# Post-norm attention and ternary-weight gated FFN on eight cores: projection order, turned maxima, block copies, row sums and the last weight chunks rearranged

**Trace summary.** One profiled execution on the slowest core, in us unless ns is written; L12 is line 12 of the kernel. 1 busy time (PEld: TensorE's weight loads), 2 busy tenths in 40 slices (PEclk: granted clock), 3 DMA queues, 4 the chain that ended last, 5 costly groups with the idle time before them and its releaser, 6 DMA issues.

```text
span 1807.3 us, 23575 instructions; the slowest of 8 cores (1796.9 to 1807.3 us)
## 1 busy us (share of the span) xinstructions
PE 1735.4 (96%) x7844; PEld 876.8 (49%) x7844; DVE 1092.8 (60%) x1916; ACT 450.0 (25%) x594; POOL 195.8 (11%) x212
## 2 busy tenths in 40 slices
PE   5899999999789999999999999999999999999997
PEld 4666666665334444444444444444444444444443
DVE  1387766674675556566666666655556666666642
ACT  1266676776311111111111111111111111111110
POOL 1000098304610000000000000000000000000000
PEclk9999999999989999999999999999999999999999
DMA  9878877867632223222222322222232222222112
GB/s 305 265 227 257 261 234 254 256 235 228 192 71 53 53 56 68 69 54 53 53 54 63 54 58 53 53 53 53 66 67 62 53 53 53 65 53 59 41 36 59
DMA packets 204885, 196.56 MB, mean 109 GB/s; under 512 B 170336, under 2 KB 170336, under 8 KB 203744
## 3 DMA queue, kind: packets, MB, share of 16 engines
q1 hardware_dynamic: 202896, 176.71, 35.9%
q0 software_dynamic: 1872, 18.35, 3.2%
HBM read 136.32 MB, written 16.78 MB: 85 GB/s over the span
## 4 chain that ended last, share of the span: by engine, by line
PE 86%; DVE 7%; issue 3%; DMA 3%; ACT 1%; POOL 1%; DVEq 0%; SPq 0%; POOLq 0%; ACTq 0%
PE ps_y L881 24%; PE ps_a L904 21%; PE ps_a L897 21%; PE ps_y L824 3%; PE ps_m L736 3%; PE ps_y L828 3%; PE ps_a L845 3%; PE ps_a L847 3%; DMA xts<-xT 1%; DVE h L566 1%; DVE mpar L441 1%; PE ps_m L766 1%; PE ps_a L790 1%; PE ps_a L799 1%; PE ps_a L806 1%
## 5 line engine op out<-in xcount | busy, mean ns | idle before, releaser
L897 PE MATMUL ps_a<-wg,xq 128*128 128x512 fp8e4 x2048 | 488.3, 382 | 11.6 <-DMA xq<-xf 10.4
L904 PE MATMUL ps_a<-wu,xq 128*128 128x512 fp8e4 x2048 | 487.3, 381 | 5.8 <-DVE h L566 5.2
L717 ACT ACTIVATE sg<-ps_a,sgu 128x512 f32<-128x512 f32 x256 | 176.5, 690 | 1109.5 <-PE ps_a L897 1100.6
L881 PE MATMUL ps_y<-wd,hqT 128*128 128x512 fp8e4 x2048 | 447.2, 379 | 3.5 <-DVE xb L552 3.5
L566 DVE TENSOR_TENSOR h<-sg,ps_a 128x512 f32<-128x512 f32 x256 | 175.3, 685 | 415.4 <-PE ps_a L904 405.0
L897 PEld LDWEIGHTS ps_a<-wg,xq 128*128 128x128 f16 x2048 | 198.3, 98 | 257.5 <-issue 26.0
L904 PEld LDWEIGHTS ps_a<-wu,xq 128*128 128x128 f16 x2048 | 200.1, 98 | 253.6 <-issue 21.5
L881 PEld LDWEIGHTS ps_y<-wd,hqT 128*128 128x128 f16 x2048 | 200.3, 98 | 245.5 <-issue 4.4
L441 DVE TENSOR_REDUCE mpar<-ps_m 128x1 f32<-128x512 f32 x256 | 171.5, 688 | 114.1 <-PE ps_m L736 111.1
L569 DVE TENSOR_REDUCE hmx<-h 128x1 f32<-128x512 f32 x256 | 175.7, 686 | 26.4
L365 POOL TENSOR_TENSOR rst<-vep,mhalf 128x1 f32<-128x1 f32 x64 | 35.1, 548 | 1345.5 <-DVE vep L499 1345.5
(11 more groups left out here) (84 smaller groups left out, 985.4 us busy)
## 6 DMA issues: line engine op xcount, KB each, us to landing
wst<-wgT SPq DMA_DIRECT2D x64, 512.0 KB, 6.2
wst<-wuT SPq DMA_DIRECT2D x64, 512.0 KB, 5.1
wst<-wdT SPq DMA_DIRECT2D x64, 512.0 KB, 5.7
xb<-x SPq DMA_DIRECT2D x32, 512.0 KB, 3.8
out<-xb SPq DMA_DIRECT2D x32, 512.0 KB, 2.7
xts<-xT POOLq DMA_DIRECT2D x7, 2048.0 KB, 21.2
xts<-xT POOLq DMA_DIRECT2D x4, 512.0 KB, 12.9
wqkv<-w_qkv POOLq DMA_DIRECT2D x1, 1536.0 KB, 10.6
```

The lines of the kernel that those rows point to most:

```text
L717: s.activation(sg[:, k % 2, :], ps_a[:, k % 2, :], ACTF.Silu, bias=0.0, scale=sgu[:, t % 4, 0:1]).then_inc(sm["sil"], 1)
L881: i = pe.matmul(ps_y[:, hf_, :], hqT[:, t % 2, oc, :], wd8[:, oc, hf_ * 512:(hf_ + 1) * 512], start=(oc == 0), stop=(oc == NOC - 1))
L897: i = pe.matmul(ps_a[:, k % 2, :], xq[:, t % 2, ic, :], wg8[:, ic, ob * 512:(ob + 1) * 512], start=(ic == 0), stop=(ic == NHC - 1))
L904: i = pe.matmul(ps_a[:, 2 + k % 2, :], xq[:, t % 2, ic, :], wu8[:, ic, ob * 512:(ob + 1) * 512], start=(ic == 0), stop=(ic == NHC - 1))
```

**Old kernel.**

| what | value |
|---|---|
| time, median of 3 runs | 1810.44 us (1808.28 to 1886.22) |
| profiled execution | 1808.82 us |
| its span, slowest core | 1807.3 us (cores 1796.9 to 1807.3) |
| busy, TensorE / VectorE / ScalarE / GpSimd | 1735.4 / 1092.8 / 450.0 / 195.8 us |

**Task.**

```python
# per batch element: x 4096 x 1024, one head of 128, FF = 4096
q, k, v = x @ w_q, x @ w_k, x @ w_v
A = softmax(q @ k.T / sqrt(128));  h = (A @ v) * mask
x = layernorm(x + h @ w_o)
def wq(w):  s = 1/clip(mean|w|, 1e-5);   return clip(round(w*s), -1, 1)/s
def aq(x):  s = 127/clip(max|x|, 1e-5);  return clip(round(x*s), -128, 127)/s   # per row
g = silu(aq(x) @ wq(w_gate).T);  u = aq(x) @ wq(w_up).T
x = layernorm(x + aq(g*u) @ wq(w_down).T)
```

**Change tried.** In the first stage k comes ahead of q, the scores of a block are made in the same block (two behind q, two behind v), and ScalarE copies k first. Weight loads begin when the seventh block of x has landed, no longer the fourth. The row maxima are turned by an fp32r matmul instead of an fp32 one. ScalarE copies the results of a query block behind the first exponential of the next one, and TensorE waits for the two copies separately. Row sums are turned behind the attention matmuls of group 3, and those of the last block in FFN tile 3. The last 30 chunks are all finished by ScalarE and spread over 20 FFN blocks instead of 16.

```diff
--- before.py
+++ after.py
@@ -36,6 +36,7 @@
 NX = 6
 LAG = 2
 
+N_LAST = 162
 
 
 CH = []
@@ -69,7 +70,7 @@
             FREE[_i] = ("wav", _cv)
     else:
         _k = len(QUANT) - 1
-        ON_ACT[_i] = _k % 3 != 2
+        ON_ACT[_i] = _k % 3 != 2 or _i >= N_LAST
         if ON_ACT[_i]:
             _cq += 1
             FREE[_i] = ("wq", _cq)
@@ -117,19 +118,17 @@
             _wait = 2
 assert len(SC_AT) == 2
 N_ATT = _n
-
+assert N_ATT == N_LAST
+
+N_FB = 20
 FFN_CH = {}
 _left = NCH - _n
-for _t in range(2):
-    for _o in range(NOB):
-        _z = _t * NOB + _o + 1
-        k = _left * _z // 16 - _left * (_z - 1) // 16
-        if _n < ND1 and _n + k > ND1:
-            k = ND1 - _n
-        if _z == 16:
-            k = NCH - _n
-        FFN_CH[(_t, _o)] = list(range(_n, _n + k))
-        _n += k
+for _z in range(N_FB):
+    k = _left * (_z + 1) // N_FB - _left * _z // N_FB
+    FFN_CH[(_z // NOB, _z % NOB)] = list(range(_n, _n + k))
+    _n += k
+assert _n == NCH
+
 
 MX_AT = [2, 2, 3, 2, 2, 3, 2, 2, 3, 2, 2, 3, 2, 2, 0, 0]
 
@@ -212,7 +211,7 @@
     wpar = small("wpar", [P, 96], F32, 384)
     mpar = small("mpar", [P, 8, 4], F32, 128)
     rinv = small("rinv", [P, NT], F32, 128)
-    mcol = small("mcol", [P, 4], F32, 16)
+    mcol = small("mcol", [P, 4], F32R, 16)
     maskf = small("maskf", [P, 1], F32, 4)
     nmag = small("nmag", [P, 1], F32, 4)
     mhalf = small("mhalf", [P, 1], F32, 4)
@@ -294,7 +293,7 @@
                          ).then_inc(sm["od%d" % (u % NX)], 16)
 
 
-        sy.wait_ge(sm["ldx%d" % (NXT - 1)], 16)
+        sy.wait_ge(sm["ldx2"], 32)
         n_ld = 0
         for b in range(NQB):
             for j in range(16):
@@ -318,7 +317,7 @@
                     while n_ld < NCH and PREV[n_ld] < i:
                         w_load(n_ld)
                         n_ld += 1
-                while t == 1 and ob == 7 and n_ld < NCH:
+                while (t, ob) == (2, 3) and n_ld < NCH:
                     w_load(n_ld)
                     n_ld += 1
                 if ob == 2 and t >= 1:
@@ -392,13 +391,13 @@
                         w_shift(i)
                 if b == NQB - 1 and j == 7:
                     rstd((1, 0))
-        for t in range(2):
+        for t in range(3):
             for ob in range(NOB):
                 if ob == 3:
                     rstd((1, t + 1))
-                for i in FFN_CH[(t, ob)]:
+                for i in FFN_CH.get((t, ob), []):
                     w_shift(i)
-        for t in range(2, NT):
+        for t in range(3, NT):
             if t >= LAG + 1:
                 rstd((2, t - LAG - 1))
             if t + 1 < NT:
@@ -636,7 +635,7 @@
                     post_stats(t - LAG - 1)
                 if ob == 2 and t + 1 < NT:
                     pre_stats(t + 1)
-                if ob == 3 and t == 0:
+                if ob == 5 and t == 3:
                     row_inv(NQB - 1)
                 if ob == 3 and t >= LAG + 1:
                     post_out(t - LAG - 1)
@@ -684,14 +683,20 @@
                    ps_a[:, 3, :].rearrange("p (a b) -> p a b", a=4)
                    ).then_inc(sm["evt"], 1)
 
+        def heads(b):
+
+            s.wait_ge(sm["av"], 16 * (b + 1))
+            s.copy(qt[:, b * 512:(b + 1) * 512], ps_y[:, 0, :]).then_inc(sm["hev"], 1)
+            s.copy(rsrow[:], ps_y[0:1, 1, :]).then_inc(sm["hev"], 1)
+
         for sb in range(NQB):
             sl = slice(sb * 512, (sb + 1) * 512)
+            s.wait_ge(sm["pk"], sb + 1)
+            s.copy(kt[:, sl], ps_a[:, 1, :]).then_inc(sm["ek"], 1)
+            if sb >= 1:
+                v_tokens(sb - 1)
             s.wait_ge(sm["pq"], sb + 1)
             s.copy(qt[:, sl], ps_a[:, 0, :]).then_inc(sm["eq"], 1)
-            if sb >= 1:
-                v_tokens(sb - 1)
-            s.wait_ge(sm["pk"], sb + 1)
-            s.copy(kt[:, sl], ps_a[:, 1, :]).then_inc(sm["ek"], 1)
             s.wait_ge(sm["pv"], sb + 1)
             s.copy(vt[:], ps_a[:, 2, :]).then_inc(sm["ev"], 1)
         v_tokens(NQB - 1)
@@ -704,10 +709,10 @@
                 bk = 2 * (g % 2)
                 s.activation(pt[:, g % 3, :, :], ps_a[:, bk:bk + 2, :], ACTF.Exp,
                              bias=0.0, scale=ATT_SCALE).then_inc(sm["pexp"], 1)
+                if j == 0 and b >= 1:
+                    heads(b - 1)
                 chunks(ATT_CH[(b, j)])
-            s.wait_ge(sm["av"], 16 * (b + 1))
-            s.copy(qt[:, b * 512:(b + 1) * 512], ps_y[:, 0, :]).then_inc(sm["hev"], 1)
-            s.copy(rsrow[:], ps_y[0:1, 1, :]).then_inc(sm["hev"], 1)
+        heads(NQB - 1)
         for t in range(NT):
             for ob in range(NOB):
                 k = t * NOB + ob
@@ -743,7 +748,7 @@
             k = slot()
             for q in range(4):
                 i = pe.matmul(ps_m[0:1, k, q * P:(q + 1) * P], mcol[:, q:q + 1],
-                              identf[:], start=True, stop=True)
+                              identr[:], start=True, stop=True)
             i.then_inc(sm["mx"], 1)
 
         def turn_sums(b):
@@ -782,24 +787,25 @@
             if sb >= 1:
                 pe.wait_ge(sm["ldx%d" % (sb % NXT)],
                            16 * (sb // NXT + (1 if sb % NXT else 0)))
-            if sb >= 1:
-                pe.wait_ge(sm["eq"], sb)
+                pe.wait_ge(sm["ek"], sb)
             for hc in range(NHC):
                 if sb == 0 and hc % 2 == 0:
                     pe.wait_ge(sm["lx%d" % (hc // 2)], 16)
-                i = pe.matmul(ps_a[:, 0, :], wqkv[:, hc, 0:DH], xts[:, sb % NXT, hc, :],
-                              start=(hc == 0), stop=(hc == NHC - 1))
-            i.then_inc(sm["pq"], 1)
-            if sb >= 1:
-                v_turn(sb - 1)
-                pe.wait_ge(sm["ek"], sb)
-                for q in range(4):
-                    score_slot(sb - 1, q)
-            for hc in range(NHC):
                 i = pe.matmul(ps_a[:, 1, :], wqkv[:, hc, DH:2 * DH],
                               xts[:, sb % NXT, hc, :],
                               start=(hc == 0), stop=(hc == NHC - 1))
             i.then_inc(sm["pk"], 1)
+            if sb >= 1:
+                v_turn(sb - 1)
+                pe.wait_ge(sm["eq"], sb)
+            for hc in range(NHC):
+                i = pe.matmul(ps_a[:, 0, :], wqkv[:, hc, 0:DH], xts[:, sb % NXT, hc, :],
+                              start=(hc == 0), stop=(hc == NHC - 1))
+            i.then_inc(sm["pq"], 1)
+            pe.wait_ge(sm["ek"], sb + 1)
+            pe.wait_ge(sm["eq"], 1)
+            score_slot(sb, 0)
+            score_slot(sb, 1)
             if sb >= 1:
                 pe.wait_ge(sm["ev"], sb)
             for hc in range(NHC):
@@ -807,10 +813,10 @@
                               xts[:, sb % NXT, hc, :],
                               start=(hc == 0), stop=(hc == NHC - 1))
             i.then_inc(sm["pv"], 1)
+            score_slot(sb, 2)
+            score_slot(sb, 3)
         v_turn(NQB - 1)
-        pe.wait_ge(sm["ek"], NQB)
-        for q in range(4):
-            score_slot(NQB - 1, q)
+        pe.wait_ge(sm["eq"], NQB)
         turn_max(0)
         pe.wait_ge(sm["evt"], NQB)
 
@@ -818,11 +824,13 @@
             b, j = g // 16, g % 16
             pe.wait_ge(sm["pexp"], g + 1)
             if j == 0 and b >= 1:
-                pe.wait_ge(sm["hev"], 2 * b)
+                pe.wait_ge(sm["hev"], 2 * b - 1)
             for c in range(2):
                 kc = 2 * j + c
                 pe.matmul(ps_y[:, 0, :], vtok[:, kc, :], pt[:, g % 3, c, :],
                           start=(kc == 0), stop=(kc == 31))
+            if j == 0 and b >= 1:
+                pe.wait_ge(sm["hev"], 2 * b)
             for c in range(2):
                 kc = 2 * j + c
                 i = pe.matmul(ps_y[0:1, 1, :], ones_r[:, 0:1], pt[:, g % 3, c, :],
@@ -854,8 +862,6 @@
                 if (b, j) in SC_AT:
                     k = SC_AT.index((b, j))
                     sum_weights(1 + k, 2 * k, 2 + k)
-                if j == 3 and b >= 1:
-                    turn_sums(b - 1)
                 if b == NQB - 1 and j == 5:
                     o_proj(0)
                 if j == 15 and b < NQB - 1:
@@ -863,6 +869,8 @@
                     row_at[b + 1] = n_mx[0]
                 if g >= 1:
                     attend(g - 1)
+                if j == 3 and b >= 1:
+                    turn_sums(b - 1)
                 if n_sl == 3:
                     score_slot(m // 4, 4 * (b + 1) + m % 4)
                     m += 1
@@ -909,7 +917,7 @@
                     if t == 0:
                         pe.wait_ge(sm["hev"], 2 * NQB)
                     o_proj(t + 1)
-                if t == 0 and ob == 2:
+                if t == 3 and ob == 4:
                     turn_sums(NQB - 1)
             if t >= LAG:
                 down(t - LAG)
```

**After the run.** The kernel now needs 2.5% less time.

| | before | after |
|---|---|---|
| median | 1809.43 us (4 runs, 1808.28 to 1886.22) | 1764.0 us (4 runs, 1763.32 to 1766.07) |
| ratio, 95% interval | 1 | 0.9753 [0.9734, 0.9772] |
| span by core | 1796.9 to 1807.3 us | 1752.8 to 1761.8 us |
| busy, TensorE | 1735.4 us | 1713.3 us |

The kernel became 2.5% faster, 45 us. Some executions of whatever kernel, as the one of 1886.22 us, are several per cent longer; ratios and comparisons leave them out. The table splits the span of each core at three points: the first score matmul of the attention, the first gate matmul of the FFN and the first down matmul. The numbers are worked out from the start times in the traces of all eight cores; a mean over the cores stands first, the slowest core behind it.

The account below looks back on a forecast made before the run. TensorE was taken to bound the kernel from the projections to the end. Gains of 12, 4, 10 and 11 us sum to 37; less 2 for new waits, this gave 1775 us, range 1763 to 1795.

Parts of the forecast that it names:

- Projections, taken as 12 us: First stage: score matmuls split in pairs around v no longer wait for VectorE's maxima; 10 us over seven blocks, about 2 more.
- The 2 us taken for the last block: Last block of the projections: only two scores remain exposed there, worth about 2 us.
- Row maxima turned by fp32r matmuls in place of fp32 ones, taken as 4 us: Attention: a turning of maxima, about 1 us, takes perhaps 0.5 in one pass; 4 us for eight.
- ScalarE's copies of a query block behind the next exponential, and the row sums behind the attention matmuls, taken as 10 us together: Attention: 7.6 us of waits for the exponential nearly vanish, most of 4.5 us at row sums goes; 10 us for both.
- FFN entry, taken as 11 us: FFN entry: without VectorE's waits for GpSimd and the last block's row sums, TensorE waits and runs at low clock less; 11 us.
- the half that was forecast for the waits: FFN entry: without VectorE's share of late chunks about half the waits go, but the transposes stay exposed.
- Two us taken off for ScalarE's new load: New waits, as ScalarE carries every late chunk and may hold the Silu: 2 us off the gain.
- The slower outcome: Late chunks hold VectorE and ScalarE in the attention, and Silu by 2 us in 20 FFN blocks: 1820 us; over 2% slower, 0.04.

**Why the prediction was right, and which term was too small.**

The prediction forecast 1775 us with a range of 1763 to 1795; the kernel took 1764.0, near the lower end. Its chances leaned the other way by a little: 0.47 for over 2% faster, which came true, and 0.49 for a change within 2%. The causes that it named were the right ones, but the gain was 45 us and not 35, and its sizes ranked them wrongly: the projections stood first and the copies and row sums of the attention third, while the latter gave most. The main cause of the outcome is that TensorE no longer stands behind short work of other engines, nor runs as long at half clock behind such waits, in three stages: 13.1 us in the projections, 20.9 in the attention and 12.3 at the FFN entry (from the first gate matmul to the first down matmul) on the mean core. With the three attention parts alone put back (turned maxima, copies of a query block, row sums) the kernel took 1784.0 us, with the order of the projections alone 1777.2.

- **Projections, taken as 12 us: right.** Four score matmuls in one piece wait for VectorE's maxima through two banks of PSUM. Two behind q and two behind v don't, and a block fell from 8.1 to 6.76 us, 9.3 us over seven blocks. With the old order put back, and the late weight loads kept, the attention began at 89.1 us and not at 77.7: 11.4 of the 13.1 us are the order. The 2 us taken for the last block fit the other 2.1, but not by its shorter waits alone: ahead of the attention TensorE ran at half clock (1.2 GHz) for 3.3 us with the old order and for 0.3 with the new one. Another 1.0 us is the first turning of maxima, which stood in fp32 at the end of the stage.
- **Row maxima turned by fp32r matmuls in place of fp32 ones, taken as 4 us: too small, 5.6 us.** The prediction halved the 0.96 us of a turning. It fell to a quarter: 0.24 us from the first matmul to the next work. The trace has eight records before, 0.11 us apart, and four after, 0.06 us apart, so fp32 took two records per matmul, each almost twice as long. The Trainium skill's page "FP8 and Floating Point Precision", section "TensorE Precision Notes", says that true fp32 is four passes through the array. If an fp32r matmul is one pass, a turning falls to a quarter by that rule, and the trace agrees (0.96 to 0.24 us).
- **ScalarE's copies of a query block behind the next exponential, and the row sums behind the attention matmuls, taken as 10 us together: this term was mis-sized, they gave about 14.6.** The profile before named 7.6 us of waits for the exponential and 4.5 us at the row sums, 12.1 in all; the prediction took 10 of them and set down nothing for the clock behind these waits. The waits fell to 0.4 and 0.5 us. With the row sums alone put ahead again the attention was 5.0 us longer, with the maxima alone in fp32 again 4.6, with all three parts as before 19.2. That leaves 9.6 us for the copies, by subtraction: they were not put back alone. For the row sums the working closes: 3.7 us of waits and about 1.5 of clock. In the middle of the attention the eight cores together had 15 stretches at 1.2 GHz before, none after, 13 with all three parts back, 8 with the row sums alone and none with the maxima alone. They are 3.4 us long, and each costs about 1.7 us of work. Of the copies' 9.6 us, 7.0 are named waits; the clock has a share in the rest, and how large it is stays open.
- **FFN entry, taken as 11 us: right for the whole, 12.3 us on the mean core and 9.0 on the slowest.** TensorE's idle time there fell from 17.1 to 10.5 us and its time at half clock from 19.6 to 6.4, which is worth another 6.6 us at most. The idle time fell by 39%, not quite the half that was forecast for the waits: on the mean core those for transposed tiles fell from 9.3 to 3.8 us, but those for VectorE's products rose from 4.1 to 6.0. That VectorE, waiting for GpSimd's second pass, held the products and the transposes was right: with every third of the late weight chunks finished by VectorE again the entry was 5.5 us longer, and both waits rose, by 1.9 and 1.7 us. With the row sums of the last query block turned in FFN tile 0 again it was 4.6 us longer, mostly by the clock, and 1.2 of that came back later, since those matmuls now stand in tile 3. If the parts add up, 2.2 us are left for the spread over 20 blocks; that was not tried alone.
- **Two us taken off for ScalarE's new load: right in kind.** ScalarE waited 23.6 us for GpSimd (14.8 before), and one Silu held TensorE for 2.0 us on the slowest core (1.2 before). The slower outcome, with VectorE and ScalarE held by late weights in the attention and Silu held in 20 blocks, did not come: the query blocks took 38.4 to 40.4 us where they had taken 39.5 to 44.0, at a DMA share of 0.91.

About 1.7 us of the attention's gain isn't covered by the three parts; 0.4 of it was lost again with the old order of the projections. The times lost by putting back the projections, the three attention parts, VectorE's late chunks and the last row sums (13.2, 20.0, 3.4 and 4.0 us) sum to 41 of 45 us. Where the rest lies stays open.

What lengthens the FFN entry of the slowest core now is SyncE's queue; this is read from its trace, and no kernel was tried for it. On that core the quantized rows of tile 2 are ready at 447.7 us, but the transpose is issued at 451.52. Instructions of that core after the change (start, duration, engine, line):

```profile
442.81 8.55 SPq L271 DMA_DIRECT2D wst<-wdT  x6
...
447.25 0.43 DVE L542 TENSOR_SCALAR xf<-xf 128x1024 f16<-128x1024 f16 x1
...
449.81 1.15 ACT L667 ACTIVATE wd<-wst,nmag 128x1024 fp8e4<-128x1024 f32 x1 [5.60 <-POOL wst L370]
451.52 1.27 SPq L280 DMA_TRANSPOSE xq<-xf  x1
...
457.94 1.44 PE L905 MATMUL ps_a<-wg,xq 128*128 128x512 fp8e4 x3 [7.63 <-DMA xq<-xf]
```

SyncE stands at a weight load whose buffer ScalarE still holds, ScalarE waits for GpSimd, and GpSimd for a load that could only be issued at 442.81, behind a transpose that kept the queue for 10.46 us. On the fastest core the same transpose is issued at 446.81 us, right behind the rows, and TensorE waits for it 0.8 us in place of 7.6. There the products of VectorE are the longer wait, 7.1 us in three.

**What to carry to other kernels.**

This advice rests on one kernel. Where two PSUM banks are shared with a reducing engine, put the matmuls that use them in pairs between longer work, and put small turnings behind work that gives the other engine time; count such a wait at its full named size, and add the clock that falls behind it (here 3.7 us of waits at the row sums were worth 5.0). Put copies that free an accumulator behind the next exponential if that one doesn't need them, and let each reader wait for its own copy. Judge a part of a program on eight cores by the traces of all of them, since a part worth 5.5 us on the mean core moved the slowest by 3.4.

**What the hardware showed beyond that.**

The eight cores run the same program, yet their FFN entries spread from 94.6 to 103.5 us after the change, where they had been within 109.1 and 112.7. The issue of one transpose of 128 x 4096 kept SyncE's queue for 8.4 us on the fastest core and for 10.46 us on the slowest, and the next one of that size took 5.0 us on the fastest. The waits for transposed tiles split the cores in the same way: 0.7 to 2.0 us on the four with entries of 94.6 to 96.3 us, 5.1 to 7.6 us on the four with 99.2 to 103.5. Why the queue is slower on some cores is not shown.

A wait can also cost more by the clock than by itself. With the last row sums back in tile 0, TensorE's idle time at the FFN entry grew by 1.3 us and its time at half clock by 6.0 us, and the entry became 4.6 us longer.
